# Second attention: the scores for the row maxima, each head on 64 rows of the TensorE array

## The edit

The scores for the maxima use only the upper part of q: the stationary operand is the head's own 64 rows of `q1`, the moving one the same 64 rows of `kHH`. For each piece of at most 516 keys the matmul of head 0 (rows 0 to 63) is followed by that of head 1 (rows 64 to 127), head 0 into the first bank of the ring's tile, head 1 into the second. The keys of a long query tile are cut into pieces, each with a slot in `mm`; one VectorE reduction takes a piece of both heads, and one more takes the maximum over the slots. The ring is used 10 times a pair for the scores, not 12. The mask matmuls stay as they were, on 128 rows. ScalarE writes the four upper parts of both heads first, GpSimd sets the persistent keys of both heads ahead of its subtractions, both rows of maxima leave at the end of the turn, and the load for the pair after next waits on another semaphore.

Cut to its core:

```diff
@@ -820,20 +820,23 @@
     EB = 4
-    USES = [[(0, 0, True), (1, P + NPM, True), (2, CH, True)], [(3, 0, False)], [(4, 0, True)], [(5, 0, True)],
-            [(6, 0, True)], [(7, 0, False)]]
+    USES = [[(0, 0, 0, 0, P + NPM), (1, 0, P + NPM, 0, 2 * P + NPM)],
+            [(2, 0, 0, 0, 3 * P + NPM), (3, 1, 3 * P + NPM, 0, NPM), (7, 1, 3 * P + 2 * NPM, 0, NPM)],
+            [(3, 0, 0, NPM, CH + NPM)],
+            [(4, 0, 0, 0, CH)], [(4, 1, 0, CH, 5 * P + NPM), (5, 1, P + NPM, CH, 6 * P + NPM)], [(5, 0, 0, 0, CH)],
+            [(6, 0, 0, 0, CH)], [(6, 1, 0, CH, 7 * P + NPM)],
+            [(7, 0, 0, NPM, CH + NPM)], [(7, 2, 0, CH + NPM, S + NPM)]]
     LAST_USE = len(USES) - 1
-    APART = [i for tiles in USES for i, _, with_pm in tiles if not with_pm]
-    PMC = 3 * P + 2 * NPM
-    V8_USE, V8_AT = 2, S - P
-
-    SCORES_AT = {3: [(0, 0)], 4: [(0, 1), (0, 2)], 5: [(0, 3)], 6: [(0, 4)], 7: [(0, 5)],
-                 8: [(1, 0)], 9: [(1, 1)], 10: [(1, 2)], 11: [(1, 3)], 12: [(1, 4)], 13: [(1, 5)]}
-    LOW_AT = {1: 0, 5: 1}
+    SLOTS = 3
+    V8_USE, V8_AT = 1, 3 * P + 3 * NPM
+    SCORES_AT = {3 + u: u for u in range(len(USES))}
+    LOW_AT = {1: 0, 3: 1}
     QK_AT = {1: 0, 2: 1}
-    TURN_AT, COPY_AT = 10, 9
-    STACKS_AT = {-1: [(0, 0), (0, 1)], 0: [(0, 2)], 1: [(0, 3)], 2: [(1, 0)], 3: [(1, 1)], 4: [(1, 2)], 5: [(1, 3)]}
-    SA_USES = 2 * (1 + 2 + 2 * len(USES) + 2 + 1)
+    COPY_AT = 9
+    STACKS_AT = {-1: [(0, 0), (0, 1)], 0: [(1, 0)], 1: [(1, 1)], 2: [(0, 2)], 3: [(0, 3)], 4: [(1, 2)], 5: [(1, 3)]}
+    SA_USES = 2 * (1 + 2 + len(USES) + 2 + 1)
...
-        m8, pm8 = two("max_", [P, NI]), two("pm_max", [P, len(APART)])
+        mm, m8 = sb("max_slots", [P, NI, 2, SLOTS]), sb("max_", [P, NI, 2])
...
-                wait_if(sp, ql_done, n * 2 - 2 if not isinstance(n, int) or n >= 2 else 0)
+                wait_if(sp, v8_done, n - 1)
...
-                    if m == TURN_AT:
-                        row_out(0, p)
-                        if not (isinstance(n, int) and n + 2 >= NPAIR):
-                            load_w(n + 2, p)
-                row_out(1, p)
+                if not (isinstance(n, int) and n + 2 >= NPAIR):
+                    load_w(n + 2, p)
+                for h in range(2):
+                    row_out(h, p)
...
-            def scores(n, p, h, u):
+            def scores(n, p, u):
                 if u == 0:
-                    pe.wait_ge(stack_done, n * 8 + 4 * h + 4)
-                    pe.wait_ge(ql_done, n * 2 + h + 1)
-                    pe.wait_ge(pm_done, n * 4 + 2 * h + 1)
+                    pe.wait_ge(stack_done, n * 8 + 4)
+                    pe.wait_ge(pm_done, n * 4 + 3)
                 s = sa_use()
-                for i, col, with_pm in USES[u]:
-                    qi = q1[p][h][:, i * P:(i + 1) * P]
-                    first = 0 if with_pm else NPM
-                    keys = (i + 1) * P + NPM - first
-                    for a in range(0, keys, CH):
-                        b = min(a + CH, keys)
-                        last = nc.tensor.matmul(s[:, col + a:col + b], qi, kHH[p][h][:, first + a:first + b], start=True, stop=(b < keys))
-                    last = nc.tensor.matmul(s[:, col + keys - P:col + keys], idb[:], maskq[:], start=False, stop=True)
-                if u == 0:
-                    for t, i in enumerate(APART):
-                        last = nc.tensor.matmul(s[:, PMC + t * NPM:PMC + (t + 1) * NPM], q1[p][h][:, i * P:(i + 1) * P],
-                                                kHH[p][h][:, 0:NPM], start=True, stop=True)
-                if u == V8_USE and h == 0:
-                    last = nc.tensor.matmul(s[0:NPM, V8_AT:V8_AT + P], hb[p][:, S:S + NPM], w[p][:, 2, :], start=True, stop=True)
+                for i, _, col, first, end in USES[u]:
+                    masked = end == (i + 1) * P + NPM
+                    for h in range(2):
+                        at = h * CH + col
+                        last = nc.tensor.matmul(s[:, at:at + end - first], q1[p][h][rows(h), i * P:(i + 1) * P],
+                                                kHH[p][h][rows(h), first:end], start=True, stop=not masked)
+                    if masked:
+                        for h in range(2):
+                            at = h * CH + col + end - first
+                            last = nc.tensor.matmul(s[:, at - P:at], idb[:], maskq[:], start=False, stop=True)
+                if u == V8_USE:
+                    for h in range(2):
+                        at = h * CH + V8_AT
+                        last = nc.tensor.matmul(s[0:NPM, at:at + HD1], hb[p][:, S:S + NPM], w[p][:, 2, h * HD1:(h + 1) * HD1],
+                                                start=True, stop=True)
                 last.then_inc(sa_full, 1)
             def max_turn(n, h):
                 s, _ = st_use()
-                pe.wait_ge(m_done, n * 2 + h + 1)
-                nc.tensor.transpose(s[0:NI, 0:P], m8[h][:], k["ident"][:]).then_inc(st_full, 1)
+                pe.wait_ge(m_done, n + 1)
+                nc.tensor.transpose(s[0:NI, 0:P], m8[:, :, h], k["ident"][:]).then_inc(st_full, 1)
...
+                    pe.wait_ge(stack_done, n * 8 + 8)
+                    pe.wait_ge(ql_done, n * 2 + h + 1)
...
-            def maxima(n, p, h, u):
+            def maxima(n, p, u):
                 s, use = full()
-                todo = [(m8[h][:, i:i + 1], s[:, col:col + (i + 1) * P + NPM * with_pm]) for i, col, with_pm in USES[u]]
-                if u == 0:
-                    todo.append((pm8[h][:], s[:, PMC:PMC + len(APART) * NPM].rearrange("q (i m) -> q i m", m=NPM)))
-                for dst, src in todo:
-                    last = nc.vector.tensor_reduce(dst, src, AX, ALU.max)
-                if u == V8_USE and h == 0:
-                    last = nc.vector.tensor_copy(v[p][0:NPM, NI, :, :], s[0:NPM, V8_AT:V8_AT + P].rearrange("q (h x) -> q h x", h=2))
+                heads = s[:].rearrange("q (h x) -> q h x", h=2)
+                if u == V8_USE:
+                    nc.vector.tensor_copy(v[p][0:NPM, NI, :, :], heads[0:NPM, :, V8_AT:V8_AT + HD1]).then_inc(v8_done, 1)
+                for i, slot, col, first, end in USES[u]:
+                    last = nc.vector.tensor_reduce(mm[:, i, :, slot], heads[:, :, col:col + end - first], AX, ALU.max)
                 last.then_inc(sa_free, 1)
                 if u == LAST_USE:
                     dve.wait_ge(sa_free, use + 1)
-                    apart = m8[h][:, APART[0]::APART[1] - APART[0]]
-                    nc.vector.tensor_tensor(apart, apart, pm8[h][:], ALU.max).then_inc(m_done, 1)
+                    nc.vector.tensor_reduce(m8[:], mm[:], AX, ALU.max).then_inc(m_done, 1)
...
             def low_k(n, p):
+                pool.wait_ge(stack_done, n * 8 + 1)
+                wait_if(pool, kl_done, n * 2)
                 for h in range(2):
-                    R = rows(h)
-                    pool.wait_ge(stack_done, n * 8 + 4 * h + 2)
-                    wait_if(pool, kl_done, n * 2 + h)
                     head = n % NP1 * 2 + h
                     for part, dst in enumerate((kHH[p][h], kL1[p][h])):
                         nc.gpsimd.tensor_copy(dst[:, 0:NPM], pmp[:, bass.ds(head, 1), part, :].rearrange("q o m -> q (o m)")).then_inc(pm_done, 1)
-                    pool.wait_ge(pm_done, n * 4 + 2 * h + 2)
+                pool.wait_ge(pm_done, n * 4 + 4)
+                for h in range(2):
+                    R = rows(h)
+                    pool.wait_ge(stack_done, n * 8 + 2 * h + 2)
                     nc.gpsimd.tensor_tensor(kL1[p][h][R, NPM:NPM + S], qk32[1][R, :], kHH[p][h][R, NPM:NPM + S].bitcast(F32),
                                             ALU.subtract).then_inc(kl_done, 1)
```

More of the change, by code:

```diff
@@ L877, in attention1 @@
         rec_done, oT_done, x_done, heads_added, pm_done = sem("rec_done"), sem("oT_done"), sem("x_done"), sem("heads_added"), sem("pm_done")
-        max_done = sem("max_done")
+        v8_done = sem("v8_done")
         with nc.Block() as prep:
@@ L912, in _ @@
                 nc.vector.memset(ones[:], 1.0)
+                nc.vector.memset(mm[:], NEG)
                 n = 0
@@ L1115, in body @@
                             uses[m, h] = scores_t(before, 1 - p, h, m)
-                    if n is not None:
-                        for h, u in SCORES_AT.get(m, ()):
-                            scores(n, p, h, u)
+                    if n is not None and m in SCORES_AT:
+                        scores(n, p, SCORES_AT[m])
                     if ahead is not None and m in QK_AT:
@@ L1123, in body @@
                             pv(before, 1 - p, h, m - 2, uses[m - 2, h])
-                    if n is not None and m == TURN_AT:
-                        max_turn(n, 0)
                 if ahead is not None:
@@ L1128, in body @@
                 if n is not None:
-                    max_turn(n, 1)
+                    for h in range(2):
+                        max_turn(n, h)
                 if before is not None:
```

(29 more changed lines are left out.)

## The program it belongs to

```python
def _L1_attn_ref(x, norm_weight, w_qkv, w_out, persist_mem):
    ...
    h = rms_norm(x, norm_weight)
    qkv = h @ w_qkv.T
    q, k, v = jnp.split(qkv, 3, axis=-1)
    ...
    q = apply_rope(q)
    k = apply_rope(k)
    k = jnp.concatenate([pm, k], axis=2)
    v = jnp.concatenate([pm, v], axis=2)
    scale = dim_head ** (-0.5)
    scores = jnp.einsum('bhid,bhjd->bhij', q, k) * scale
    causal = j <= i + (kv_len - n)
    scores = jnp.where(causal, scores, jnp.finfo(scores.dtype).min)
    attn = jax.nn.softmax(scores, axis=-1)
    out = jnp.einsum('bhij,bhjd->bhid', attn, v)
    ...
    return out @ w_out.T
```

## Where the time went without the edit

| | |
|---|---|
| median of 3 runs (range) | 3103.89 us (3100.96 to 3107.32) |
| profiled execution, its own time | 3098.44 us |
| its span | 3096.6 us |
| busy over the span | PE 89%, PEld 53%, DVE 73%, ACT 51%, POOL 27% |
| second attention | from about 1015 to 2560 us of the span |
| DVE maximum of 128x260, mean (1200 to 2500 us) | 417 ns |
| DVE maximum of 128x1024, mean (same) | 1217 ns |
| two 4-column matmuls (L1041, at 1814.16) until the next matmul starts | 0.29 us |

### Its profile

One profiled execution on the slowest core, in us unless ns is written; L12 is line 12 of the kernel. 1 busy time (PEld: TensorE's weight loads), 2 busy tenths in 40 slices (PEclk: granted clock), 3 DMA queues, 4 the chain that ended last, 5 costly groups with the idle time before them and its releaser, 6 DMA issues. The chain is left out here.

```text
span 3096.6 us, 49361 instructions
## 1 busy us (share of the span) xinstructions
PE 2754.1 (89%) x15616; PEld 1631.4 (53%) x15616; DVE 2261.9 (73%) x3851; ACT 1593.6 (51%) x2652; POOL 825.6 (27%) x735
## 2 busy tenths in 40 slices
PE   4888888887755799999999999999999987999998
PEld 2111111114533466566565665665665656888888
DVE  6999999996666788888888889888888752322222
ACT  2899999995311344444444444444444434444443
POOL 0000000003321544544544435445445320000000
PEclk7899999999887799999999999999999998999999
DMA  5311111100001000000000000000000001000000
GB/s 160 74 32 31 30 30 30 30 0 2 7 8 40 13 17 19 9 19 19 9 19 19 9 19 13 15 19 9 19 19 9 10 1 62 4 8 4 5 4 8
DMA packets 38906, 66.51 MB, mean 21 GB/s; under 512 B 4973, under 2 KB 23542, under 8 KB 38298
## 3 DMA queue, kind: packets, MB, share of 16 engines
q1 hardware_dynamic: 38810, 65.24, 7.5%
HBM read 37.70 MB, written 10.49 MB: 16 GB/s over the span
## 5 line engine op out<-in xcount | busy, mean ns | idle before, releaser
L357 DVE TENSOR_REDUCE s_neg_max<-s_scores 128x1 f32<-128x1024 f32 x512 | 597.5, 1214 | 35.4 <-PE s_scores L298 28.2
L382 ACT ACTIVATE s_exps<-s_scores,s_neg_max 128x1024 f32<-128x1024 f32 x512 | 569.7, 1115 | 58.2 <-DVE s_neg_max L357 54.3
L1274 DVE TENSOR_TENSOR s_exp_sum<-s_exp_sum,s_exps 128x512 f32<-128x512 f32 (+4 forms) x768 | 523.3, 724 | 19.0 <-PE s_outT L1084 14.8
L1173 ACT ACTIVATE s_exps<-s_scoresT 128x512 f32<-128x512 f32 (+3 forms) x640 | 287.1, 473 | 398.5 <-PE s_scoresT L1064 159.3
L298 PE MATMUL s_scores<-s_q_stack,s_k_stack 96*128 96x512 bf16 x1024 | 314.2, 393 | 86.3 <-ACT s_exps L382 49.8
L1232 DVE TENSOR_REDUCE s_max<-s_scores 128x1 f32<-128x132 f32 (+7 forms) x512 | 369.8, 750 | 25.9 <-PE s_scores L1038 20.2
L1063 PE MATMUL s_scoresT<-s_q,s_kHH 128*128 128x512 f32 (+3 forms) x768 | 339.8, 443 | 6.9 <-DMA s_q<-s_max_rows 1.7
L1520 ACT ACTIVATE s_hT<-s_ps_h,s_b 128x512 f32<-128x512 f32 x288 | 192.9, 691 | 225.1 <-PE s_ps_h L1453 224.3
L312 PE MATMUL s_post_acc<-s_exps,s_v_scaled 128*32 128x512 f32 x2048 | 275.9, 612 | 22.5 <-ACT post L372 21.8
L1607 DVE SCALAR_TENSOR_TENSOR s_acc<-s_ps_o,s_gates,s_acc 128x128 f32<-128x128 f32 x256 | 72.0, 344 | 304.1 <-PE s_ps_o L1466 304.1
L1084 PE MATMUL s_outT<-s_exps,s_v 128*64 128x512 f32 (+3 forms) x1280 | 293.6, 493 | 0.0
(11 more groups left out here) (198 smaller groups left out, 4684.0 us busy)
## 6 DMA issues: line engine op xcount, KB each, us to landing
s_h_batch<-hT SPq DMA_DIRECT2D x32, 512.0 KB, 3.3
s_q_stack<-q_parts SPq DMA_DIRECT2D x48, 192.0 KB
s_k_stack<-k_parts SPq DMA_DIRECT2D x48, 192.0 KB
s_w<-qkv_wT SPq DMA_DIRECT2D x32, 192.0 KB, 2.3
k_parts<-s_qk_parts SPq DMA_DIRECT2D x40, 128.0 KB, 2.4
q_parts<-s_qk_parts SPq DMA_DIRECT2D x24, 128.0 KB, 2.4
s_w<-w1T SPq DMA_DIRECT2D x1, 2304.0 KB, 9.0
s_w<-w2T SPq DMA_DIRECT2D x1, 2304.0 KB
```

The costliest lines, as they stand in the source:

```text
L357: nc.vector.tensor_reduce(nm[:, u % RING, h:h + 1], ps[n % RING][:], AX, ALU.max, negate=True).then_inc(max_ready, 1)
L382: nc.scalar.activation(e[:, u % RING, h, :], ps[n % RING][:], ACT.Exp, bias=nm[:, u % RING, h:h + 1], accum_out=den[:, u % RING, h:h + 1]) ...
L1173: nc.scalar.activation(out[:, 0:n_q], stp[r][:, 0:n_q], ACT.Exp, scale=SCALE).then_inc(st_free, 1)
L1274: nc.vector.tensor_tensor(esum[h][c][:, to], esum[h][c][:, to], e[h][RANK[m] % EB][:, of], ALU.add).then_inc(add_done, 1)
```

## A guess before measuring

TensorE was taken to bound the second attention (busy 482.8 of 500 us). Streaming saved, tiling changes added and VectorE's shorter wait summed as 3103.9 - 86 + 84 - 19 = 3083 us, range 3030 to 3140.

## Timing with the edit

Run time went up by 3.1%.

The changed kernel took 3204.97 us (median of 4 runs, 3186.96 to 3207.55), the kernel before 3103.8 us (median of 4 runs). The ratio is 1.0313, 95% interval 1.0274 to 1.0352: slower by about 101 us, where 3083 us and a range of 3030 to 3140 us had been given.

The account below looks back on a forecast made before the run.

Parts of the forecast that it names:

- 86 us of streaming saved: Second attention, TensorE's scores for the maxima: two heads side by side save 2.7 us a pair, 86 us in all.
- 84 us for about 22 more changes of tiling a pair: TensorE around the full-array mask matmuls: each change costs 0.12 us, 2.6 us a pair, 84 us added in all.
- the four 4-column matmuls: Part of the streaming gain on TensorE: they become two side by side pairs, about 0.5 us less a pair.
- moved: VectorE's maxima: 15 reductions for 18, two combining operations fewer, ring used 10 times; counted 0.6 us a pair, 19 us.
- the path to the slower side: A change of tiling costs 0.18 us, as weights cannot be loaded ahead: TensorE gets 42 us more, 3128 us.

## Afterwards

### Why the prediction was wrong

**The main cause.** The changed kernel is slower because VectorE's subtraction for head 1 (the rest of q, 1024 columns) was moved from block 5 to block 3 of a pair's turn, ahead of the first maxima, into the stretch where GpSimd's long operations are under way. With that one placement put back and all else of the change left in, the kernel took 3040.0 us instead of 3205.0 us, 2.0% under the kernel before (3103.8 to 3107.7 us). The rest of the change is a gain of 64 us, and on top of that rest this move costs 165 us.

**How it costs so much.** Head 1's subtraction takes 3.28 us on average in the changed kernel (1200 to 2400 us), and 1.22 us both in the kernel before and with it put back; head 0's takes 2.22 us in all three. But its own stretch is the smaller part. From VectorE's first addition in these blocks to its first reduction of 1024 columns it is 15.22 us in one pair of the changed kernel (1817.41 to 1832.63 us), and 9.04 us with the subtraction in block 5 (1780.10 to 1789.14 us), where VectorE does the same operations. Of the 6.2 us, 2.05 are the subtraction (3.27 against 1.22 us) and some 4.0 the additions behind it: 2.95 against 1.98 us for two of 260 columns, 3.75 against 0.68 us for four of 132 and 4 columns. The two additions of 388 columns ahead took 3.2 us in both, so they do not explain the difference. The reason for the second part is in the waits of GpSimd: its sum for q must wait for this subtraction. In block 5 that held GpSimd back for 3.94 us, and VectorE had this time to itself; with the subtraction early, GpSimd's sums and products start sooner and meet the additions. That split is read from the traces of two kernels and was not tested by a run of its own.

The first maxima were read 6.6 us after TensorE had begun their scores, both ring tiles were full, and TensorE stood 5.15 us in three waits. Then its granted clock fell to 0.50 and the next matmuls ran at half rate.

By pair, with the distance of the reciprocals as the length of a pair, the busy share of 1200 to 2400 us, and the mean of the granted clock in 120 windows of 10 us (what the clock costs is one minus the clock, times the pair, as there are only the full and the half level):

| | pair us | TensorE idle us | clock, its cost us |
|---|---|---|---|
| before | 46.83 | 1.48 | 0.986, 0.66 |
| changed | 50.22 | 3.96 | 0.943, 2.87 |
| changed, subtraction in block 5 | 44.81 | 0.62 | 1.000, 0.00 |

From before to changed, idle time grew by 2.5 us and the clock's cost by 2.2 us a pair; the pair grew by 3.4 us, 1.3 us less than the two together. Idle time spent at the low clock is in both columns: from changed to the subtraction in block 5, where TensorE's work is the same, the two columns fall by 6.2 us and the pair by 5.4, so 0.8 us is counted twice. That leaves some 0.5 us of TensorE's work that went away, an estimate. The execution behind the last row took 3028.1 us, 12 us under the median of its kernel. By these sizes the clock takes nearly as much again as the waits.

**GpSimd is the other half of the cause.** With GpSimd's operations on q and k cut to 64 of 1024 columns the changed kernel, the subtraction still in block 3, took 3013.9 us and the kernel before, cut the same way, 3027.9 us. The loss needs both: the early place and GpSimd's full operations. The mechanism is in the timeline: two additions of 388 columns took 3.18 us beside GpSimd and 1.03 us later in the same pair without it, while the two reductions of 264 and 520 columns in PSUM took 1.02 us with GpSimd at work (1783.21 us) and without (1823.82 us). The Trainium skill, page "SBUF — State Buffer", section "Who interferes with whom", says that a VectorE instruction with two SBUF inputs contends with a GpSimd instruction that reads SBUF, and its section "Summary: rules for kernel authors" that the second one to issue blocks until the first is done. By that rule the trace agrees: VectorE's 3.27 us from 1820.62 us are GpSimd's operation up to 1822.81 us and then about 1.1 us of its own.

**What was right.** The prediction set 86 us of streaming saved against 84 us for about 22 more changes of tiling a pair, at 0.12 us each. The entry into a 64-row matmul did cost 0.12 us more (0.16 us after a mask instead of 0.04), and two heads side by side took 0.43 us instead of 0.61. With the score matmuls on the full array the changed kernel took 3190.7 us, 14 us less, with overlapping intervals; and with GpSimd's operations cut, where TensorE hardly waits, the whole change was worth 14 us. So streaming and tiling together are close to neutral, as forecast. The two terms that cancel, 86 and 84 us, were not measured apart. The trace shows 13 entries a pair into 64-row matmuls, and as many ways out. One part of the streaming gain was too large: the four 4-column matmuls took 0.31 us instead of 0.58, a saving of 0.3 us and not 0.5. The Trainium skill, page "TensorEngine Tiling (Array Packing)", section "Key Properties", says that a change of the tiling mode drains the engine; those 0.12 us agree with it. Of the 19 us between the two profiled executions only 7 lie in this stage (49.99 against 50.22 us a pair). The idle time is the same there, and the clock (0.955 on the full array, 0.943 on 64 rows) is worth 0.6 us a pair by the sum above; so the matmuls themselves would take some 0.4 us a pair more on the full array, an estimate from the traces and not tested by itself.

**What failed.** The step on VectorE's work, the one named "moved", did. It counted VectorE's instructions (15 reductions for 18, 0.8 us a pair less) and concluded that TensorE's wait on the path would shrink by 0.6 us a pair. VectorE's operations on the maxima did get cheaper, by 1.6 us a pair (11.5 instead of 13.1), but the wait grew from 3.5 to 9.1 us a pair (90.7 us over 25.6 pairs, 218.5 us over 23.9, 1200 to 2400 us; the part that is hidden included). The order of the two subtractions stood in the diff and was not priced: neither that one moved ahead of the first maxima, nor that it would meet GpSimd there and let GpSimd's next operations start sooner, nor what the clock takes after a wait. For the same reason the path to the slower side was wrong: it was sought in a dearer change of tiling (given as 3128 us, though 3083 and 42 make 3125), and the measured time lay above even that.

**The gain behind it.** With the subtraction back in block 5, the change takes 2.0 us a pair off the kernel before. Where GpSimd does not interfere, the gap is only 14 us in all, or 0.4 us a pair (44.57 to 44.16 us). So most of the 64 us (3103.8 to 3040.0 us) is not TensorE's own work, but less waiting and a clock that stays up: idle 1.48 to 0.62 us and the clock's cost 0.66 to 0 us a pair. Which part of the new order of maxima brings that was not separated.

### What to carry to other kernels

Price what a diff moves as carefully as what it adds: one VectorE operation set ahead of the results that TensorE waits for cost 165 us here, while the whole redesign was worth 14 us where GpSimd did not interfere. Before an operation with two SBUF inputs is moved, look in the timeline at what GpSimd does there, and at which of its operations wait for the one that is moved: here the late subtraction also kept GpSimd away from VectorE's additions. And when TensorE is the limit and its granted clock falls after a wait, add the clock's cost to the wait's: it was nearly as large here.

### What the runs showed of the hardware

- VectorE's two-input additions in SBUF took 3.18 us for two of 388 columns beside GpSimd's subtractions and 1.03 us without; GpSimd's own operations of 1024 columns took 2.4 to 2.6 us in that pair. A VectorE addition of only 4 columns (1830.31 us), begun while GpSimd was at work, took 2.32 us instead of 0.15. Cutting GpSimd's columns was worth 80 us to the kernel before and 191 us to the changed one.
- After three waits of 5.15 us in all, TensorE's granted clock was 0.50 for at least 4 us (1836 to 1840 us), though TensorE was then busy throughout. With the subtraction in block 5, where no single wait for the maxima was longer than 1.0 us, its mean was 1.000 over 1200 us.
- Two 64-row matmuls of 512 columns overlap, 0.43 us instead of 0.61, and each entry to that tiling costs 0.12 us: a single pair of 512 columns between full-array matmuls gained 0.06 us.
